# Key-value products and mix additions on GpSimd, decay and receptance in PSUM

**Profile.** One profiled execution on the slowest core, in us unless ns is written; L12 is line 12 of the kernel. 1 busy time (PEld: TensorE's weight loads), 2 busy tenths in 40 slices (PEclk: granted clock), 3 DMA queues, 4 the chain that ended last, 5 costly groups with the idle time before them and its releaser, 6 DMA issues.

```text
span 1828.3 us, 13030 instructions
## 1 busy us (share of the span) xinstructions
PE 1497.4 (82%) x4160; PEld 585.7 (32%) x4160; DVE 1701.9 (93%) x1942; ACT 507.1 (28%) x696; POOL 224.6 (12%) x166
## 2 busy tenths in 40 slices
PE   5757688888988888985889888888798887988849
PEld 2212233333432333332333333333243333433323
DVE  5899999999999999999899999999989999999951
ACT  1113231413323322332223323132231413323221
POOL 0011101111022100111001110121101110012000
PEclk9969799998999999998899989999899898998979
DMA  5335224552345413465334531455224551355411
GB/s 215 92 95 146 58 69 117 148 134 84 87 134 151 113 69 93 130 159 181 103 93 130 164 98 54 119 146 142 70 87 123 133 156 55 93 130 131 129 46 46
DMA packets 90338, 206.71 MB, mean 113 GB/s; under 512 B 6048, under 2 KB 6432, under 8 KB 84896
## 3 DMA queue, kind: packets, MB, share of 16 engines
q1 hardware_dynamic: 77552, 180.72, 36.3%
q10 hardware_dynamic: 12720, 25.17, 4.3%
HBM read 63.26 MB, written 8.39 MB: 39 GB/s over the span
## 4 chain that ended last, share of the span: by engine, by line
DVE 60%; issue 19%; PE 18%; DMA 1%; ACT 1%; SPq 0%; POOL 0%; DVEq 0%; POOLq 0%
DVE states L605 26%; DVE ring L614 12%; DVE ring L597 8%; PE work L774 6%; PE pbonus L844 3%; PE py L844 2%; PE py L853 2%; PE work L782 2%; DVE rt L557 1%; DVE stats L634 1%; DVE stats L730 1%; DVE xres L727 1%; DVE mix_k L550 1%; DVE xr L627 1%; DVE sx L544 1%
## 5 line engine op out<-in xcount | busy, mean ns | idle before, releaser
L605 DVE TENSOR_TENSOR_SCAN states<-wt,srow,ring 128x512 f32<-128x512 f32 x512 | 615.4, 1266 | 0.0
L515 POOL COPY states<-srow 128x4 f32<-128x4 f32 x128 | 199.2, 1556 | 1166.3 <-DVE ring L614 1166.3
L876 PE MATMUL py<-ring,cst 128*32 128x512 f32 x1024 | 165.8, 724 | 215.7 <-DVE ring L614 215.2
L597 DVE TENSOR_TENSOR ring<-ring,kt 128x1024 f32<-128x1024 f32 x256 | 301.5, 1221 | 0.1
L614 DVE TENSOR_TENSOR ring<-states,rt 128x1024 f32<-128x1024 f32 x256 | 299.7, 1213 | 0.0
L774 PE MATMUL work<-xa,wa 128*128 128x512 f32 x256 | 139.0, 691 | 3.1 <-DVE xa L563 3.1
L782 PE MATMUL work<-wf,ya 128*128 128x512 f32 x256 | 124.5, 637 | 5.2 <-DVE ya L587 5.2
L876 PEld LDWEIGHTS py<-ring,cst 128*32 128x32 f32 x1024 | 21.7, 114 | 321.1 <-DVE ring L614 286.8
L774 PE MATMUL work<-gate,wf 128*128 128x512 f32 x256 | 117.6, 605 | 5.6 <-DVE gate L550 5.6
L774 PE MATMUL work<-mix_v,wa 128*128 128x512 f32 x256 | 121.1, 617 | 0.2 <-DVE mix_v L563 0.2
L782 PE MATMUL work<-wf,kk 128*128 128x512 f32 x256 | 119.5, 613 | 0.0
(11 more groups left out here) (108 smaller groups left out, 1728.8 us busy)
## 6 DMA issues: line engine op xcount, KB each, us to landing
ring<-vt SPq DMA_DIRECT2D x512, 256.0 KB
wf<-in_weights_f SPq DMA_DIRECT2D x32, 1024.0 KB, 9.9
wa<-in_weights_a SPq DMA_DIRECT2D x8, 1024.0 KB, 12.6
out<-xres ACTq DMA_DIRECT2D x7, 1024.0 KB, 4.2
mix_k<-in_x ACTq DMA_DIRECT2D x4, 1024.0 KB, 8.2
xres<-in_x ACTq DMA_DIRECT2D x4, 1024.0 KB, 5.3
mix_k<-out ACTq DMA_DIRECT2D x4, 1024.0 KB, 8.9
xres<-out ACTq DMA_DIRECT2D x4, 1024.0 KB, 5.0
```

The costliest lines, as they stand in the source:

```text
L515: nc.gpsimd.tensor_copy(states[:, :, 0], srow[:, c, VG * q:VG * q + VG]).then_inc(column_ready.sem, 1)
L597: nc.vector.tensor_tensor(part, part, kt[:, h:h + 1].broadcast_to([P, 2, T]), ALU.mult).then_inc(kv_done.sem, 1)
L605: nc.vector.tensor_tensor_scan(states[:, i, 1:], wt[:, h], ring[:, s, i], srow[:, c, VG * q + i:VG * q + i + 1], ALU.mult, ALU.add).then_i ...
L876: ins = nc.tensor.matmul(py[c % 2][Q * i:Q * (i + 1), :], cst[:, REDUCE, Q * q:Q * (q + 1)], ring[:, j % SLOTS, i], start=q == 0, stop=False)
```

**Starting point.**

| what | before |
|---|---|
| median of three executions | 1832.17 us |
| the profiled execution, its own time | 1830.1 us |
| span of that execution | 1828.3 us |
| VectorE (DVE) busy | 1701.9 us, 93% |
| TensorE (PE) busy | 1497.4 us, 82% |
| ScalarE (ACT) busy | 507.1 us, 28% |
| GpSimd (POOL) busy | 224.6 us, 12% |
| granted TensorE clock, mean | 0.922 |

**Computes.**

```python
xn = ln(x); sx = shift(xn, state) - xn
t = tanh((xn + sx * maa_x) @ maa_w1)                   # 5 branches of 32
xw, xk, xv, xr, xg = [xn + sx * (maa[f] + t[f] @ maa_w2[f]) for f in range(5)]
w = exp(-exp(time_decay + tanh(xw @ decay_w1) @ decay_w2))
r, k, v, g = xr @ Wr.T, xk @ Wk.T, xv @ Wv.T, silu(xg @ Wg.T)
def step(s, r, k, v, w):                               # per head, s is 16 x 16
    a = k[:, None] * v[None, :]
    return a + w[:, None] * s, r @ (u * a + s)         # scanned over 512 tokens
x = x + (group_norm(y) * g) @ Wo.T
xc = ln(x); sxc = shift(xc, state) - xc
x = x + sigmoid((xc + sxc * fr) @ fWr.T) * (square(relu((xc + sxc * fk) @ fWk.T)) @ fWv.T)
```

**Change tried.** The key-value products and the product of receptance and key go from VectorE to GpSimd, and so do the 20 additions of the mixes of each turn. The decay and the receptance of the current tile are written by ScalarE into two banks of PSUM, `pw` and `pr`, where the scans and the receptance products read them; the work banks go from 4 to 3 and the bank of the variance is given up. The terms of the mixes use four scratch tiles instead of two. The bonus is added to the sums by VectorE (`ysum`) and no longer by a matmul, the variance goes back into the bank of the sums, and the order of the projections between the groups is shifted. Cut to its core:

```diff
-WORK = 4
+WORK = 3
...
-        rt = sb("rt", [P, 2, T])
+        rt = sb("rt", [P, T])
         vt = sb("vt", [P, 2, T])
-        wt = sb("wt", [P, 2, T])
+        wt = sb("wt", [P, T])
...
-        scratch = [rk[:], rt[:, 0]]
+        scratch = [rk[:], rt[:], vt[:, 1], kt[:, 1]]
 
         work = [ctx.enter_context(nc.psum_tensor(f"work{i}", [P, 512], F32)) for i in range(WORK)]
         py = [ctx.enter_context(nc.psum_tensor(f"py{i}", [P, 512], F32)) for i in range(2)]
         pbonus = ctx.enter_context(nc.psum_tensor("pbonus", [P, 512], F32))
-        pvar = ctx.enter_context(nc.psum_tensor("pvar", [P, 512], F32))
+        pw = ctx.enter_context(nc.psum_tensor("pw", [P, 512], F32))
+        pr = ctx.enter_context(nc.psum_tensor("pr", [P, 512], F32))
...
-                leave(("w", n, c), wt[:, c % 2], ACT.Exp, exp_done, bias=va[:, TDECAY, c:c + 1])
+                done = w_ready.at(n, c)
+                if done > 0:
+                    act.wait_ge(w_ready.sem, done)
+                leave(("w", n, c), wt[:], ACT.Exp, exp_done, bias=va[:, TDECAY, c:c + 1])
+
+            def place_w(n, c):
                 act.wait_ge(exp_done.sem, exp_done.at(n, c + 1))
-                nc.scalar.activation(wt[:, c % 2], wt[:, c % 2], ACT.Exp, scale=-1.0).then_inc(w_ready.sem, 1)
+                if n > 0 or c > 0:
+                    act.wait_ge(scan_done.sem, scan_done.at(n, VG * GROUPS * c))
+                nc.scalar.activation(pw[:], wt[:], ACT.Exp, scale=-1.0).then_inc(w_ready.sem, 1)
+
+            def leave_r(n, c):
+                done = pr_ready.at(n, c)
+                if done > 0:
+                    act.wait_ge(pr_ready.sem, done)
+                    act.wait_ge(rk_ready.sem, rk_ready.at(n, c))
+                leave(("r", n, c), rt[:], ACT.Identity, r_ready)
+
+            def place_r(n, c):
+                act.wait_ge(r_ready.sem, r_ready.at(n, c + 1))
+                if n > 0 or c > 0:
+                    act.wait_ge(rs_ready.sem, rs_ready.at(n, 2 * GROUPS * c))
+                nc.scalar.activation(pr[:], rt[:], ACT.Identity).then_inc(pr_ready.sem, 1)
...
-                act.wait_ge(y_ready.sem, y_ready.at(n, c + 1))
-                if c > 0:
-                    act.wait_ge(var_ready.sem, var_ready.at(n, c))
-                nc.scalar.activation(sq[:], py[c % 2][:], ACT.Square).then_inc(sq_ready.sem, 1)
+                act.wait_ge(ysum_ready.sem, ysum_ready.at(n, c + 1))
+                done = var_ready.at(n, c)
+                if done > 0:
+                    act.wait_ge(var_ready.sem, done)
+                nc.scalar.activation(sq[:], uv[:], ACT.Square).then_inc(sq_ready.sem, 1)
 
             def deviation(n, c):
                 act.wait_ge(var_ready.sem, var_ready.at(n, c + 1))
-                if c > 0:
-                    act.wait_ge(yg_ready.sem, yg_ready.at(n, c))
-                nc.scalar.activation(yn[:], pvar[:], ACT.Ln, bias=eps[:, 0:1]).then_inc(yln_done.sem, 1)
+                done = yg_ready.at(n, c)
+                if done > 0:
+                    act.wait_ge(yg_ready.sem, done)
+                nc.scalar.activation(yn[:], py[c % 2][:], ACT.Ln, bias=eps[:, 0:1]).then_inc(yln_done.sem, 1)
                 act.wait_ge(yln_done.sem, yln_done.at(n, c + 1))
-                nc.scalar.activation(yn[:], yn[:], ACT.Exp, scale=-0.5).then_inc(ystd_done.sem, 1)
+                nc.scalar.activation(py[c % 2][:], yn[:], ACT.Exp, scale=-0.5).then_inc(ystd_done.sem, 1)
...
+                    ffn_key(n - 1, 3)
+                    receptance(n - 1, 0)
+                    receptance(n - 1, 1)
+                place_w(n, 1)
+                place_r(n, 1)
+
                 if after:
-                    ffn_key(n - 1, 3)
-
+                    receptance(n - 1, 2)
+                    receptance(n - 1, 3)
+                leave_w(n, 2)
                 square(n, 0)
+                leave_tile(n, "v", 2, vt, v_ready)
                 deviation(n, 0)
-                if after:
-                    receptance(n - 1)
-                act.wait_ge(rs_ready.sem, rs_ready.at(n, 2 * GROUPS))
-                leave_w(n, 2)
-                leave_tile(n, "v", 2, vt, v_ready)
                 leave_tile(n, "k", 2, kt, k_ready)
-
+                leave_r(n, 2)
                 act.wait_ge(vectors_f_in.sem, vectors_f_in.at(n // B, 16))
                 affine(n, 0)
-                leave_tile(n, "r", 2, rt, r_ready)
                 leave_gate(n, 0)
-
-                act.wait_ge(rs_ready.sem, rs_ready.at(n, 2 * 2 * GROUPS))
+                place_w(n, 2)
+                place_r(n, 2)
...
+            def products(n, j):
+                c, q = j // GROUPS, j % GROUPS
+                s, h = j % SLOTS, c % 2
+                if q == 0:
+                    pool.wait_ge(k_ready.sem, k_ready.at(n, c + 1))
+                pool.wait_ge(vb_in[s].sem, vb_in[s].at(n, (j // SLOTS + 1) * VG * 16))
+                for i in range(2):
+                    part = ring[:, s, 2 * i:2 * i + 2]
+                    nc.gpsimd.tensor_tensor(part, part, kt[:, h:h + 1].broadcast_to([P, 2, T]),
+                                            ALU.mult).then_inc(kv_done.sem, 1)
+
+            def receptance_key(n, c):
+                pool.wait_ge(r_ready.sem, r_ready.at(n, c + 1))
+                done = bonus_sum.at(n, c)
+                if done > 0:
+                    pool.wait_ge(bonus_sum.sem, done)
+                nc.gpsimd.tensor_tensor(rk[:], rt[:], kt[:, c % 2], ALU.mult).then_inc(rk_ready.sem, 1)
...
+            def mix_add(n, i):
+                f, c = MIX_ORDER[i]
+                nc.gpsimd.tensor_tensor(MIXED[f][:, c], scratch[i % len(scratch)], xa[:, c, 1:], ALU.add).then_inc(mix_ready.sem, 1)
+
+            def mix(n, lo, hi):
+                for i in range(lo, hi):
+                    pool.wait_ge(mterm_done.sem, mterm_done.at(n, i + 1))
+                    mix_add(n, i)
+
+            def mix_pair(n, c):
+                i = MIX_ORDER.index((BR, c))
+                pool.wait_ge(mterm_done.sem, mterm_done.at(n, i + 2))
+                mix_add(n, i + 1)
+                mix_add(n, i)
+
             root(0, 0)
+            mix(0, 0, 3 * CT)
+            for c in range(CT):
+                mix_pair(0, c)
             for n in range(N):
-                for j in range(3 * GROUPS + 1):
+                products(n, 0)
+                receptance_key(n, 0)
+                for j in range(NGROUP):
                     column(n, j)
+                    if j == 3 * GROUPS and n + 1 < N:
+                        root(n + 1, 0)
+                    if j + 1 < NGROUP:
+                        products(n, j + 1)
+                        if (j + 1) % GROUPS == 0:
+                            receptance_key(n, (j + 1) // GROUPS)
                 if n + 1 < N:
-                    root(n + 1, 0)
-                for j in range(3 * GROUPS + 1, NGROUP):
-                    column(n, j)
+                    mix(n + 1, 0, 2 * CT)
                 root(n, 1)
+                if n + 1 < N:
+                    mix(n + 1, 2 * CT, 3 * CT)
+                    for c in range(CT):
+                        mix_pair(n + 1, c)
...
+                    f, c = MIX_ORDER[i]
+                    take_side(dve, n, MIXES[i])
+                    if i >= len(scratch):
+                        dve.wait_ge(mix_ready.sem, mix_ready.at(n, i - len(scratch) + 2 if i >= 3 * CT + len(scratch) else i - len(scratch) + 1))
+                    nc.vector.scalar_tensor_tensor(scratch[i % len(scratch)], side_bank(MIXES[i])[:], va[:, MAA[f], c:c + 1], sx[:, c],
+                                                   ALU.add, ALU.mult).then_inc(mterm_done.sem, 1)
+
+            def ysum(n, c):
+                dve.wait_ge(reduced.sem, reduced.at(n, GROUPS * (c + 1)))
+                dve.wait_ge(uv_ready.sem, uv_ready.at(n, c + 1))
+                nc.vector.tensor_tensor(uv[:], py[c % 2][:], uv[:], ALU.add).then_inc(ysum_ready.sem, 1)
 
             def ynorm(n, c):
                 dve.wait_ge(ystd_done.sem, ystd_done.at(n, c + 1))
-                nc.vector.tensor_tensor(yn[:], py[c % 2][:], yn[:], ALU.mult).then_inc(yn_ready.sem, 1)
+                nc.vector.tensor_tensor(yn[:], py[c % 2][:], uv[:], ALU.mult).then_inc(yn_ready.sem, 1)
...
-                s, h = j % SLOTS, c % 2
-                if q == 0:
-                    dve.wait_ge(k_ready.sem, k_ready.at(n, c + 1))
-                dve.wait_ge(vb_in[s].sem, vb_in[s].at(n, (j // SLOTS + 1) * VG * 16))
-                for i in range(2):
-                    part = ring[:, s, 2 * i:2 * i + 2]
-                    nc.vector.tensor_tensor(part, part, kt[:, h:h + 1].broadcast_to([P, 2, T]),
-                                            ALU.mult).then_inc(kv_done.sem, 1)
+                s = j % SLOTS
                 if q == 0:
                     dve.wait_ge(w_ready.sem, w_ready.at(n, c + 1))
                 if j > 0:
                     dve.wait_ge(rs_ready.sem, rs_ready.at(n, 2 * j))
```

(111 more changed lines are left out.)

75 lines of the change are left out of this document (22 added, 53 removed).

**Predicted.** VectorE set the pace before, and 1832 - 301 - 40 gave 1490 us; TensorE was then taken as the bound, its 1470 us at 90% busy ending near 1630 us. Predicted: 1630 us, range 1540 to 1720.

**After the run.** Run time went down by 7.1%.

The changed kernel takes 1700.26 us (1699.19 to 1705.78, four runs) against 1832.51 us in the same comparison: a ratio of 0.9288, 95% interval 0.9259 to 0.9318, or 132 us less. The profiled execution has a span of 1698.8 us at a mean granted clock of 0.939.

The account below looks back on a forecast made before the run.

Parts of the forecast that it names:

- 301 us of products: 256 key-value products, in VectorE's recurrence: 301.5 us leave VectorE, all of it counted as lying on the path.
- the place of decay and receptance in PSUM: Recurrence: removes the collision in which a GpSimd copy takes 2.26 us instead of 0.19; the blends keep it.
- GpSimd keeps up: Recurrence: two products and a copy within 7.0 us, 2.25 us estimated per product; at 4.7 us, near 1890 us; slower: 0.08.
- TensorE as the limit: Whole kernel: TensorE's 1497 us busy lose some 30 us; 1470 us at 90% busy end near 1630 us.
- the ring of three slots: Ring whose next load waits for a reduction: a reason TensorE can't be packed without gaps; no size of its own.
- 40 us for the mix additions: 160 additions leave VectorE, 110 us; 40 us counted, since that phase also waits for TensorE's matmuls.
- three banks: Three work banks instead of four: a reason TensorE's 1470 us can't be packed without gaps; no size of its own.

**Why the prediction was right in its direction and counted 70 us too much.**

**The main cause of the gain: the key-value products run beside VectorE.** The prediction said that 301 us of products leave the path. With these products alone put back on VectorE, the kernel took 1868.5 us instead of 1700.3, so that they are worth 168 us (164 by the ratios to before), and the rest of the change costs 33 us (1868.5 against 1835.2 before in the same comparison). The step is right, and its size was not: 168 us on the path, of 301 us of work. The rest went into new waits: over the eight recurrences VectorE had 255 us less to do, and its idle time there rose from 5 to 98 us, which leaves the 161 us by which they got shorter. The measured 1700 lies in the predicted range of 1540 to 1720 us with a limit that was not the one named, so that much of this hit is the range's width.

**Right: the place of decay and receptance in PSUM is what lets the products run beside it.** The prediction read from a small copy on GpSimd (2.26 us beside VectorE's products of two SBUF operands, 0.19 us otherwise) that the two engines exclude each other when VectorE has two operands in SBUF. With decay and receptance in SBUF and nothing else moved the kernel took 2101.9 us (one run), and the mean scan 2179 ns instead of 1262. The Trainium skill says so in "SBUF — State Buffer", section "Who interferes with whom": a VectorE instruction with two SBUF inputs contends with a GpSimd instruction that reads SBUF. The trace agrees, and shows that a scan is such an instruction, 1262 ns with one of the two in PSUM and 2179 with both in SBUF. Reading the operand in PSUM costs VectorE nothing: a scan took 1266 ns before and 1262 after, a receptance product 1213 and 1202. The price lies elsewhere, in the two banks and in ScalarE's writing, for which the scans wait 36 us.

**Right: GpSimd keeps up.** The prediction allowed a product between 1.2 and 3.2 us there; it takes 2.375 us. The Trainium skill, "GPSIMD Engine Reference", section 3.1, gives 4497 ns for an addition of 2,048 f32 elements, and half of it, 2.25 us, was the estimate for 1,024; the trace is 6% above it.

**Wrong: TensorE as the limit.** The prediction stopped at 1630 us, because TensorE's 1470 us could not be packed closer than to 90%. TensorE was busy for 1434 us, 84% of the span, and it does not set the pace. With half of the matmuls of the feed-forward part left out, TensorE's busy time fell by 125 us and the eight recurrences by 3 us of 1169. And with half the bytes of the spread left out, on top of two moved places in the queues, the kernel took 1623.9 us with TensorE at 88%. The time near 1630 us would have been a coincidence.

**What held the recurrence: two waits by the order of a queue, and behind them the transfers into the ring.** Of the 98 us that VectorE idles in the recurrences, ScalarE has 36, because it writes a decay behind two receptances (5.2 us in each of seven turns); GpSimd has 27, because it multiplies a group behind the statistics of the next turn (3.8 us in each of seven turns); and 29 are products that wait for their transfer. With the first two moved away, 63 us, the kernel gained only 20 us: in the recurrences the waits for transfers grew from 29 to 62 us, and 10 us came up as waits for the standard deviation of the normalisation. With half the bytes of the spread left out as well, the waits for transfers fell from 62 us to nothing and the kernel went from 1680.4 to 1623.9 us. These waits carry GpSimd's name in the rows of the scans, but GpSimd itself waited 270 us for the DMAs.

The prediction named the ring of three slots and gave it no price. The kernel before could have given one; the last two numbers of this row, around the start of its third recurrence, are the share of the DMA engines and GB/s:

```profile
488.00:504.00 16.00, 14.86 (x38) 6.15 (x40) 14.97 (x18) 4.97 (x8) 0.16 (x1) 1.00 0.53 136
```

A group spreads 1,024 KB; at the 136 to 142 GB/s that flow while groups are queued that is 7.4 to 7.7 us. VectorE's group took 9.25 us before and hid it; at 7.05 us it does so only where other work stands between the groups. On average VectorE has 8.5 us to do for a group (136 us for the 16 of a turn), so that the rate alone would not hold a whole turn up: the waits stand at groups in a row and behind loads of weights in the same queue. How much each of the two costs was not told apart.

**Wrong: 40 us for the mix additions.** Of 110 us that leave VectorE the prediction counted 40. With the additions back on VectorE the kernel took 1710.7 us, ratio to before 0.9316 (0.9281 to 0.9351) against 0.9288 (0.9259 to 0.9318) for the change: no difference that can be measured, in the changed kernel with its three work banks. The prediction gave as its reason for not counting all that this stage also waits for TensorE; that holds for the whole of it.

**Missed: the fourth work bank.** The prediction mentioned three banks only as a reason for gaps. The stretch between the recurrences grew from 47.3 to 53.5 us in most turns. With three banks the output projection of the last 128 tokens can't begin during the recurrence, as the other three do, and its four matmuls stand in the stretch. With three of them left out the stretch fell to 48.1 us and the kernel to 1679.0 us. So 27 of the 33 us by which the seven stretches grew hang on that projection's place, about half of it through the granted clock: the one stretch of the changed kernel that ran at 1.00 took 50.7 us, most others, at 0.94, about 53.5. The kernel itself gained only 21 us, as the recurrences grew by 6. That a fourth bank would give the same with the full sum was not tried: all eight banks are taken.

Together, in the profiled executions: the recurrences gave 161 us, the stretches took 33 us, the ends changed by 2 us, and 129.5 us remain.

**What to carry to other kernels.**

When work leaves the busiest engine, price next to the other engines also the transfers that its old pace hid: bytes of a step over the rate that the profile shows while they flow, against the new step. Before moving work to GpSimd, give VectorE's instructions beside it one operand in PSUM, but count the bank that this takes from whoever prefetched into it. A wait that the profile puts down to an engine is followed to what that engine waited for, and one such wait taken out of a row of them mostly comes back at the next.

**What the runs showed of the hardware that was not expected.**

- The spread of value rows over 128 partitions (256 KB a DMA, four to a group) keeps a flat share of 0.53 of the DMA engines, however many are queued, mostly at 130 to 145 GB/s. Late in the second to the seventh turn, mostly behind the load of the next turn's rows, it reaches 190 to 200 GB/s at that share; in the last turn, which has no such load, it stays at 149 or less in windows of 3 us. From 500 to 503 us, with weights loaded beside it, the share was 1.01 and the rate 204 GB/s. A share of 0.53 is the time of 8.5 of 16 engines, and the source of one such DMA is 8 rows, each read 16 times; whether another layout would occupy more engines was not tried.
- An instruction that is held by the other engine shows it as a longer duration, not as idle time: the gating of 687 ns took 1408 ns on average after, and 902 ns with the key-value products back on VectorE; the blend into `xr` took 747 and 1187 ns. In a row of durations this looks like a slower instruction.
- The same addition of 128x512 on GpSimd took 1.09 us for the first two channel tiles and 1.27 us for the last two where nothing held it, with either pair of scratch tiles as its input; the cause is not known. From the first turn, the second and the third tile:

```profile
59.41 1.09 POOL L572 TENSOR_TENSOR sx<-kt,xa 128x512 f32<-128x512 f32 x1 [3.93 <-DVE kt L639]
60.46 1.09 POOL L572 TENSOR_TENSOR xa<-vt,xa 128x512 f32<-128x512 f32 x1
61.51 1.27 POOL L572 TENSOR_TENSOR sx<-rt,xa 128x512 f32<-128x512 f32 x1
62.74 1.26 POOL L572 TENSOR_TENSOR xa<-rk,xa 128x512 f32<-128x512 f32 x1
```
